# A four-layer gated block: stages that took 512 tokens twice now take 1024 tokens once

## The diff under test

`nc.Fori` and the barrier at its end are gone; all stages are written out once for 1024 tokens or twice for 512. Load, turning back, gelu FFN of layer 0, single head, dense experts, both linear stages and the last attention's output stage run once over eight tiles. The narrow q/k products and heads, and the whole of layer 2's wide attention with its FFNs, run for one half and then the other through a view of the same tiles (`half_view`). In the eight-tile stages banks are used again, under new semaphores (`moved`, `read`), and the dense experts' token weights are transposed and their biases added between experts instead of at the end. To make room, `ctx` and `cwT` lie in `kT`, the weights of layer 2's FFN in the space of the dense experts' `ew1`, and `x3` in `x`. Weights of layer 2 are fetched in other stages than before, and seven instead of five sets of expert weights early. Two masks are made on GpSimd. The amount of `keep_clock` matmuls in a norm stays.

```diff
+def half_view(c, h):
...
+    v.tiles = NT
+    v.x, v.u, v.y, v.stats, v.mv = (a[:, t, :] for a in (c.x, c.u, c.y, c.stats, c.mv))
+    v.rstd, v.msq, v.newton, v.scaled = (a[:, t] for a in (c.rstd, c.msq, c.newton, c.scaled))
+    v.xT, v.ctxT = c.xT[:, tok], c.ctxT[:, tok]
+    v.m_len, v.len_bias, v.m_key, v.m_full = c.m_len[:, b, :], c.len_bias[:, b, :], c.m_key[:, b, :], c.m_full[:, t, :]
+    v.vn, v.on = c.vn[:, t, :], c.oT[:, GN * h:GN * (h + 1), :]
+    return v
...
-    c.x = sb("x_res", [P, NT, D])
-    c.u = sb("u_res", [P, NT, D])
+    c.x = sb("x_res", [P, TILES, D])
+    c.u = sb("u_res", [P, TILES, D])
     c.y = sb("y_norm", [P, TILES, D])
-    c.xT = sb("xT", [P, TOK])
-    c.ctx = sb("ctx_tok", [P, NT, D])
-    c.ctxT = sb("ctxT", [P, TOK])
+    c.xT = sb("xT", [P, TILES * P])
+    c.ctxT = sb("ctxT", [P, TILES * P])
...
+    c.vn = c.v[:, :, :].rearrange("p t (a n) -> p (t a) n", a=2)
+    c.ctx = c.kT[:, 0:2, :].rearrange("p f (t n) -> p (f t) n", n=D)
+    c.cwT = c.kT[0:16, 2:4, :].rearrange("p f n -> p (f n)")
...
-    c.wff1 = sb("wff1", [P, FF])
-    c.wff2 = sb("wff2", [P, FF // P, D])
+    c.wff1 = c.ew1[:, 0:4, :].rearrange("p e n -> p (e n)")
+    c.wff2 = c.ew1[:, 4:8, :]
...
-    c.x3 = sb("x3", [P, TILES, D])
+    c.x3 = c.x
...
+            for h in range(HALVES):
+                at = slice(h * NT, (h + 1) * NT)
+                sp.dma_start(c.x[:, at, :], tokens[1][:, at, :]).then_inc(loaded_x, 16)
+                sp.dma_start(c.ctx[:, at, :], tokens[0][:, at, :]).then_inc(loaded_ctx, 16)
+            sp.dma_start(c.len_i[:, :], A["_lenS2"].partition_broadcast(P)).then_inc(loaded, 16)
+            sp.dma_start(c.mask_u8[:, :, :], A["mask_BxS_bf1"].partition_broadcast(P)).then_inc(loaded, 16)
             sp.dma_start(c.mask_i32[:, :, :],
-                         A["mask_Bx1xSxS2_if1"].rearrange("b a (t p) k -> p (b a t) k", p=P)[:, bass.ds(half * NT, NT), :]
-                         ).then_inc(loaded, 16)
+                         A["mask_Bx1xSxS2_if1"].rearrange("b a (t p) k -> p (b a t) k", p=P)).then_inc(loaded, 16)
...
+        @block.gpsimd
+        def _(pool):
+            pool.wait_ge(loaded, 48)
...
+            for t in range(TILES):
+                pe.wait_ge(loaded_ctx, 16 * HALVES)
+                pe.transpose(c.ps[t // NT][:, t % NT * P:(t % NT + 1) * P], c.ctx[:, t, :], c.ident[:, :]).then_inc(tr, 1)
+            pe.wait_ge(turned, HALVES)
             norm.pe(pe, c)
...
+    def __init__(self, w):
+        self.w, self.jobs = w, list(range(TILES))
...
-        for t in range(NT):
+        for t in range(c.tiles):
             pe.wait_ge(ready, t + 1)
-            pe.transpose(c.ps[6 + t // 2][:, (t % 2) * P:(t % 2 + 1) * P], y[:, t, :],
+            if t >= 4 and t % 2 == 0:
+                pe.wait_ge(self.moved, t // 2 - 1)
+            pe.transpose(c.ps[6 + t // 2 % 2][:, (t % 2) * P:(t % 2 + 1) * P], y[:, t, :],
                          c.ident[:, :]).then_inc(self.turned, 1)
...
+        n, nb = c.tiles, 6
...
+def turned_heads(c, groups, g, t):
+
+    f = groups * (t // NT) + g
+    return c.oT[:, f, t % NT * P:(t % NT + 1) * P]
...
+def out_tile(c, t):
+
+    return c.ps[t % 4][:, t // 4 * P:(t // 4 + 1) * P]
...
+            for i, (h, f) in enumerate(jobs):
+                if i >= 4:
+                    pe.wait_ge(act_done, i - 3)
+                if routed and i == 3:
+                    pe.wait_ge(taken, 1)
+                pe.matmul(c.ps[4 + f][:, :], w1[:, f * P:(f + 1) * P], c.xT[:, h * TOK:(h + 1) * TOK],
+                          start=True, stop=True).then_inc(up, 1)
+            for h in range(c.tiles // NT):
+                down(h)
...
+    jobs = [(e, h) for e in range(ne) for h in range(HALVES)]
+    turn_after, bias_after, add_after = 12, 16, 20
...
+            for i, (e, h) in enumerate(jobs):
+                if i + 1 < len(jobs):
+                    up_proj(i + 1)
+                if i == turn_after:
+                    pe.wait_ge(weighted, 1)
+                    for t in range(n):
+                        mm = pe.transpose(c.ps[t // NT][0:ne, t % NT * P:(t % NT + 1) * P], c.cw[:, t, :], c.ident[:, :])
+                    mm.then_inc(wt, 1)
+                if i == bias_after:
+                    pe.wait_ge(wtc, HALVES)
+                    for t in range(n):
+                        mm = pe.matmul(c.ps[t // NT][:, t % NT * P:(t % NT + 1) * P], c.cwT[:, t * P:(t + 1) * P], c.eb2[:, :],
+                                       start=True, stop=True)
+                    mm.then_inc(biased, 1)
+                pe.wait_ge(act_done, i + 1)
+                if i >= 4:
+                    pe.wait_ge(used, NT * (i - 3))
                 for t in range(NT):
-                    mm = pe.matmul(c.ps[4 + e % 4][:, t * P:(t + 1) * P], c.qT[:, e % 2, t * P:(t + 1) * P],
+                    mm = pe.matmul(c.ps[4 + i % 4][:, t * P:(t + 1) * P], c.qT[:, i % 2, t * P:(t + 1) * P],
                                    c.ew2[:, e, :], start=True, stop=True)
                 mm.then_inc(down, 1)
...
-            pe.wait_ge(weighted, 1)
-            for t in range(NT):
-                mm = pe.transpose(c.ps[1][0:ne, t * P:(t + 1) * P], c.cw[:, t, :], c.ident[:, :])
-            mm.then_inc(wt, 1)
-            pe.wait_ge(wtc, 1)
-            for t in range(NT):
-                mm = pe.matmul(c.ps[1][:, t * P:(t + 1) * P], c.cwT[:, t * P:(t + 1) * P], c.eb2[:, :],
-                               start=True, stop=True)
-            mm.then_inc(down, 1)
+            pe.wait_ge(used, NT * len(jobs))
             norm.pe(pe, c, idle=3)
...
-EARLY = 5
+EARLY = SLOTS
...
-        with nc.Fori(0, HALVES) as half:
-            stage_load(nc, c, A, half, Norm(c.x, "layer", values=Values(c.w0, GN * P, padded=True)))
-
-
-            stage_narrow_qkv(nc, c, c.w0q, c.w0r, None, awaited=[(c.constants, c.n_constants)],
-                             fetch=attention_loads(c, A, 0) + attention_loads(c, A, 1) + ff_loads(c, A, 0))
-            stage_narrow_heads(nc, c, lambda b: c.len_bias[:, b, :])
-            stage_turn_back(nc, c, GN, DK, c.gate[:, 0:1], Norm(c.x, "layer"))
-            stage_gelu_ffn(nc, c, c.w1_0, c.b1_0, c.w2_0, c.b2_0[:, :], c.x, lambda t: c.cw[:, t, 0:1],
-                           Norm(c.x, "layer"), routed=True)
-
-
-            stage_heads(nc, c, single_units(c), 1, float(D) ** -0.5)
-            stage_turn_back(nc, c, 1, P, c.gate[:, 1:2], Norm(c.x, "layer"))
-            stage_moe1(nc, c, Norm(c.x, "rms", c.nw[:, 0:1], inner=True, later=True), awaited=[(c.attn_loaded[0], 64)])
-
-
-
+
+
+        stage_load(nc, c, A, Norm(c.x, "layer", values=Values(c.w0)), fetch=attention_loads(c, A, 0))
+        for h, v in enumerate(halves):
+            stage_narrow_qkv(nc, v, c.w0q, c.w0r, None, awaited=[(c.constants, c.n_constants)] if h == 0 else ())
+            stage_narrow_heads(nc, v, lambda b: v.len_bias[:, b, :])
+        stage_turn_back(nc, c, GN, DK, c.gate[:, 0:1], Norm(c.x, "layer"))
+        stage_gelu_ffn(nc, c, c.w1_0, c.b1_0, c.w2_0, c.b2_0[:, :], c.x, lambda t: c.cw[:, t, 0:1],
+                       Norm(c.x, "layer"), routed=True)
+
+
+        stage_heads(nc, c, single_units(c), 1, float(D) ** -0.5)
+        stage_turn_back(nc, c, 1, P, c.gate[:, 1:2], Norm(c.x, "layer"))
+        stage_moe1(nc, c, Norm(c.x, "rms", c.nw[:, 0:1], inner=True, later=True), awaited=[(c.attn_loaded[0], 64)])
+
+
+        for h, v in enumerate(halves):
+            last = h == HALVES - 1
             for l in range(2):
                 for cross in range(2):
                     k = 2 * l + cross
-                    w = c.wa[:, cross, :]
+                    fetch = (ff_loads(c, A, l) + (attention_loads(c, A, 1) if h == 0 and l == 0 else []) if not cross else
+                             attention_loads(c, A, 2) if l == 0 else () if last else attention_loads(c, A, 0))
                     stage_wide_attention(
-                        nc, c, w, masked=not cross, bias=c.bo2[:, k, :],
-                        norm=Norm(c.u, "rms", c.nw[:, 2 * (cross + 1) + l:2 * (cross + 1) + l + 1], later=not cross),
-                        fetch={1: attention_loads(c, A, 2), 2: ff_loads(c, A, 1)}.get(k, ()),
-                        awaited=[(c.ff_loaded, 48 * (l + 1)) if cross else (c.attn_loaded[1], 64 * (l + 1))])
-                stage_gelu_ffn(nc, c, c.wff1, c.bff1[:, l, :], c.wff2, c.bff2[:, :], c.u, None,
-                               Norm(c.u, "rms", c.nw[:, 6:7] if l else c.nw[:, 1:2], later=True, root=l == 1),
-                               fetch=() if l else attention_loads(c, A, 3),
-                               awaited=() if l else [(c.attn_loaded[0], 128)])
-            stage_linear(nc, c, c.proj[:, :], c.projb[:, :], c.gate[:, 2:3], Norm(c.x, "layer", later=True))
-            stage_linear(nc, c, c.signT[:, :], None, c.gate[:, 6:7],
-                         Norm(c.x, "layer", values=Values(c.w3[:, 2, :], GN * P, padded=True)))
-
-
```

(139 more changed lines are left out.)

326 lines of the change are left out of this document (157 added, 169 removed).

## What the kernel has to compute

```python
# x, ctx: (4, 256, 128) f32, so 1024 tokens of width 128
x = x + tanh(g_xattn[0]) * L0_xattn(layernorm(x), ctx)   # 16 heads of width 8, keys masked by length
x = x + tanh(g_ffn[0])   * L0_ffn(layernorm(x))          # softmax router, expert 7 alone, gelu, 512 wide
x = x + tanh(g_xattn[1]) * L1_xattn(layernorm(x), ctx)   # one causal head of width 128
x = x + tanh(g_ffn[1])   * L1_ffn(layernorm(x))          # 15 experts + 1 shared, top 3, relu, all computed densely
x = x + tanh(g_xattn[2]) * L2_xattn(layernorm(x), ctx)   # 2 layers of: self attention, cross attention (16 heads
                                                         # of 64, rotary), gelu FFN; then rmsnorm and a projection
x = x + tanh(g_ffn[2])   * L2_ffn(layernorm(x))          # x @ sign(weight).T
x = x + tanh(g_xattn[3]) * L3_xattn(layernorm(x), ctx)   # 16 heads of width 8, biases, int mask
x = x + tanh(g_ffn[3])   * L3_ffn(layernorm(x))          # 8 experts, top 2, capacity 160, and a shared FFN
```

## The kernel as it stood

| | |
|---|---|
| time, median of 3 | 1410.75 us (1408.65 to 1411.94) |
| profiled execution: its time, span | 1410.23 us, 1408.2 us |
| TensorE matmuls (PE) | 1234.3 us, 88% of the span, 8471 instructions |
| VectorE (DVE) | 903.5 us, 64% |
| ScalarE (ACT) | 703.2 us, 50% |
| `keep_clock` matmuls (L607), part of PE | 97.2 us, 736 instructions |
| mean granted TensorE clock | 0.955 of full speed |
| moved by DMA | 42.68 MB, mean 30 GB/s |

### One profiled run, no edit

The page is one execution under the profiler, slowest core; times in us unless marked ns, Lnnn a source line. Parts: engine busy times, 40 slices in busy tenths (PEclk is TensorE's granted clock), DMA queues, the critical chain, the costliest instruction groups (busy, mean ns, idle before and its releaser), DMA issues. The chain is left out here.

```text
span 1408.2 us, 24452 instructions
## 1 busy us (share of the span) xinstructions
PE 1234.3 (88%) x8471; PEld 809.4 (57%) x8487; DVE 903.5 (64%) x2814; ACT 703.2 (50%) x1947; POOL 289.0 (21%) x590
## 2 busy tenths in 40 slices
PE   1888989999899899786888989999899999787895
PEld 1456646657557567443455746657657567444484
DVE  3655677676576775564664677677576775565631
ACT  0552357476377474253452357477377474353322
POOL 1000005135035052000000005225025053000245
PEclk9998999999999999898798999999999999899998
DMA  5400000100200000121400000100200000121143
GB/s 138 137 1 1 0 1 2 60 1 2 77 1 1 1 1 2 36 78 33 138 2 1 1 1 1 61 1 1 78 1 1 1 1 2 39 73 31 62 112 29
DMA packets 45948, 42.68 MB, mean 30 GB/s; under 512 B 3977, under 2 KB 37951, under 8 KB 45820
## 3 DMA queue, kind: packets, MB, share of 16 engines
q1 hardware_dynamic: 36092, 35.38, 8.0%
q0 software_dynamic: 3280, 2.44, 1.2%
q10 hardware_dynamic: 6448, 3.24, 0.9%
HBM read 38.08 MB, written 3.96 MB: 30 GB/s over the span
## 5 line engine op out<-in xcount | busy, mean ns | idle before, releaser
L1229 POOL TENSOR_SCALAR probsT<-probsT,pair_inv 128x256 f32<-128x256 f32 x256 | 117.7, 482 | 851.3 <-DVE pair_inv L1154 851.3
L1198 DVE TENSOR_REDUCE pair_neg_max<-bank 128x2 f32<-128x512 f32 x256 | 160.2, 683 | 41.9 <-PE bank L1042 41.8
L1160 DVE COPY probsT<-bank 128x512 f32<-128x512 f32 x192 | 127.6, 678 | 57.8 <-PE bank L1062 57.8
L1274 ACT ACTIVATE probsT<-bank,pair_neg_max 128x256 f32<-128x256 f32 x256 | 117.7, 485 | 36.5 <-DVE pair_neg_max L1198 36.5
L1274 ACT ACTIVATE roped<-bank,pair_neg_max 128x256 f32<-128x256 f32 x256 | 117.7, 485 | 36.5 <-DVE pair_neg_max L1198 36.5
L1229 POOL TENSOR_SCALAR roped<-roped,pair_inv 128x256 f32<-128x256 f32 x256 | 117.5, 483 | 79.6 <-DVE pair_inv L1154 79.6
L1042 PE MATMUL bank<-kT,qT 64*128 64x256 f32 x1024 | 130.7, 383 | 0.0
L1077 PE MATMUL bank<-probsT,v_tok 128*64 128x256 f32 x1024 | 124.6, 385 | 0.0
L1042 PEld LDWEIGHTS bank<-kT,qT 64*128 64x128 f32 x1024 | 95.5, 187 | 23.2 <-issue 7.1
L1109 PE MATMUL bank<-w_attn,xT 128*128 128x512 f32 x192 | 93.6, 615 | 11.0 <-PEq L1510 4.2
L934 DVE TENSOR_REDUCE neg_max_heads<-bank 128x2 f32<-128x512 f32 x128 | 79.5, 683 | 35.0 <-PE bank L858 34.5
(11 more groups left out here) (351 smaller groups left out, 2279.4 us busy)
## 6 DMA issues: line engine op xcount, KB each, us to landing
w_attn<-in_L_ffn_rg SPq DMA_DIRECT2D x9, 256.0 KB, 6.1
w_attn<-in_L_ffn_ru SPq DMA_DIRECT2D x9, 256.0 KB, 6.1
w_attn<-in_L_ffn_rd SPq DMA_DIRECT2D x9, 256.0 KB, 6.5
w_attn<-in_L_xattn_Wq SPq DMA_DIRECT2D x4, 512.0 KB, 3.9
w_attn<-in_L_xattn_Wk SPq DMA_DIRECT2D x4, 512.0 KB, 4.8
w_attn<-in_L_xattn_Wv SPq DMA_DIRECT2D x4, 512.0 KB, 6.0
w_attn<-in_L_xattn_Wo SPq DMA_DIRECT2D x4, 512.0 KB, 7.3
w_attn<-in_L_xattn_cWq SPq DMA_DIRECT2D x4, 512.0 KB, 5.8
```

Source lines behind the costliest of these rows:

```text
L1160: dve.tensor_copy(c.probsT[:, s, :], turn_bank(4 * k + s)[:, :]).then_inc(copied, 1)
L1198: dve.tensor_reduce(c.pair_nmx[:, i % 2, s, :], scores[s][:, :].rearrange("p (t k) -> p t k", t=QT), AX.X, ALU.max, negate=True).then_inc( ...
L1229: done = pool.tensor_scalar(p, p, c.pair_inv[:, k % 2, s, t:t + 1], 1.0, ALU.mult, ALU.mult)
L1274: ex = act.activation(probs(i, s)[:, t, :], scores[s][:, t * S:(t + 1) * S], ACT.Exp, bias=c.pair_nmx[:, i % 2, s, t:t + 1], accum_out=c.p ...
```

## On the chip

New time over old: 0.969, so faster.

The kernel after takes 1366.38 us (median; 1363.58 to 1367.58) against 1410.16 us: a ratio of 0.969 (95% interval 0.967 to 0.971), 43.8 us less. The profiled execution's span is 1364.8 us, 43.4 us less than before.

The account below looks back on a forecast made before the run. The bound was taken as a TensorE chain whose stages end in norms spent waiting for VectorE or running filler. Savings of 22, 17, 9 and 12 sum to 60 us off 1410.75: 1350 us, 8 in 10 between 1325 and 1378.

Parts of the forecast that it names:

- Between gelu FFN and dense experts: Stages from gelu FFN to dense experts: one pass's idle time and filler mostly go, bias step moved; 22 us saved.
- The boundary between the passes: From first pass's output stage to second pass's first query products: 29.0 us goes, an estimated 12 comes back, 17 saved.
- The linear stages: The linear stretch, which idles 3.8 of 23.0 us and pays two norms: 9 us saved.
- Turning back the narrow heads and the output stage: Turning back the narrow heads and the shared latency of the output stage: an estimated 12 us saved.
- Wide attention and narrow heads: The stages still run by halves, most of the span, should keep their time.
- Weight loads moved: Moved weight loads have tens of us before they are needed, so they were given no gain.
- The way to a slower kernel: Merged stages: longer VectorE chains under unchanged filler lower TensorE's clock, adding 87 us, about 1437 us; slower given 0.04.

## Afterwards

### Why the prediction was right in direction and mechanism, and 16 us too high in size

The main cause of the measured outcome, 43.8 us less (1410.2 to 1366.4 us), is that a stage over eight tiles pays its fixed part once where two stages over four tiles paid it twice. TensorE's counts show where this lies: 173 filler matmuls less are 23.6 us, and its idle time is 15.2 us less (6.9 of it the wait for the context), together 38.8 of 43.4 us of span. In a norm the filler covers VectorE's chain only in part. Behind the narrow heads, filler and the wait for VectorE together took 6.1 us over four tiles (3.87 and 2.24, second pass) and 9.9 us over eight (3.88 and 6.02). Twice 6.1 less 9.9 is 2.3 of the 2.9 us that were gained there. Two runs show the cause by undoing: with gelu FFN, single head and dense experts alone run by halves again the kernel took 1385.5 us, 19.1 us more, and with the load alone split again 1375.3 us, 8.9 us more. Taking the loop away without merging anything gained 2.0 us (1408.3 against 1410.3 us), so the loop was not the reason. What is left, 13.8 us, no run isolates. The traces show gains in the two linear stages (6.7), the output stage (5.5), turning back the narrow heads (2.9) and the first products of the experts (3.1, at a higher granted clock), and a loss in the wide attention (2.9). These do not add up exactly, because of the 8.9 us of the split load only 7.1 lie in the load.

Step by step:

- **Between gelu FFN and dense experts, 22 us.** The sum held: gelu FFN, single head, its turning back and dense experts fell from 154.6 to 132.5 us for both halves. It was counted as TensorE's idle time and filler of one pass, less 6 us for longer VectorE chains, plus 4 us for moving the experts' bias step out of their tail. The total is right in part by luck. Filler fell by 13.3 us (27.0 to 13.7), as counted, and idle time by 5.4 us (20.3 to 14.9), near the 4.3 that its 10.3 less 6 come to. But the bias step gave 0.3 us and not 4: from the third expert's up-projections to the end of the experts a pass took 35.6 us with that step in the tail and 35.5 us with it between experts. In its place the products took 3.4 us less (107.3 to 103.9), which was in no term. Part of that is not the merging's: with these stages run by halves again, the experts' first products were also 3.1 us shorter than before.
- **The boundary between the passes, 17 us.** This step failed. The prediction took 29.0 us, from the output products of one pass to the query products of the next, as time that goes. But 4.2 us of it are the tail of the output stage, and 5.2 us are K and first query products, which are still done for each half. The load itself was 19.6 us, and the one load stage grew by 10.6 us (17.8 to 28.4): 9.0 us net in the traces. Of these, 2.4 went with the loop alone, and splitting the load again cost 7.1 us in its own stretch. The growth had been estimated well, at 12 us with the output stage's tiles; the stretch had been cut wrongly.
- **The linear stages, 9 us.** They gave 6.7. The idle time of 3.8 us in a pass was taken as a gain, and it did not go: TensorE idled 7.5 us in both passes before and 7.1 us after, since with eight tiles it waits 4.0 us for VectorE before the transposes of the first stage (VectorE is busy 11.06 of its 13.22 us). What went is filler, 5.5 to 1.5 us, and 2.2 us of the other products; the granted clock was 0.70 and 0.76 before and is 0.83 after.
- **Turning back the narrow heads and the output stage, 12 us.** They gave 2.9 and 5.5. Both are paced by VectorE (busy 13.28 of 16.61 us and 21.15 of 25.14 us after), which needs about 0.8 us for each tile of the output stage (a reciprocal, a product, a bias: 651.38 to 652.20 us), so twice the tiles are nearly twice the time and little is shared.
- **Wide attention and narrow heads, no change.** The narrow heads kept their time (210.7 to 210.3 us with their q/k products). The wide attention lost 2.9 of 791.8 us, 1.1 in the first half and 1.8 in the second. At the first start TensorE has idled 3.1 us instead of 2.1 behind the experts' longer norm, and the same eight product instructions take 5.08 us (granted clock 0.72) where they took 3.67 (1.00):

```profile
177.04 3.67 PE L1109 MATMUL bank<-w_attn,xT 128*128 128x512 f32 x8 [2.09 <-PEq L1510]
812.76 5.37 PE L1109 MATMUL bank<-w_attn,xT 128*128 128x512 f32 x8 [2.08 <-PEq L1510]
```

```profile
296.03 5.08 PE L1136 MATMUL bank<-w_attn,xT 128*128 128x512 f32 x8 [3.09 <-PEq L1579]
```

In the second pass before, the second line, they took 5.37 us behind 2.08 us of idling, so the idle time just ahead does not settle it alone, and the cause of this loss stays open.
- **Weight loads moved, nothing.** This held: no wait of TensorE for a weight of layer 2 appears, though these loads now lie in other stages.
- **The way to a slower kernel, a lost clock.** This was the case that longer VectorE chains let the clock fall in the merged stages. The mechanism was real and its price far too high: the mean granted clock of the whole kernel even rose, from 0.955 to 0.963. With the filler of four merged norms lengthened until VectorE's chain was nearly covered, the kernel took 1363.1 us, 3.3 us less than the changed kernel by the medians (the intervals overlap), where the prediction had priced the lost clock at 87 us. The granted clock of the merged gelu FFN rose from 0.82 to 0.94. The Trainium skill, page "TensorE: Matmul & The Clock Gate", section "Part 1: The HAM clock gate (the 'warmup' mystery)", says that "the default state is throttled, and activity releases the throttle". The trace agrees: the same 16 router products took 3.55 us at a granted clock of 0.50 behind 6.02 us of idling, and 1.92 us at 1.00 behind 0.57 us.

Of the 16 us by which 60 was too much, the boundary is 8.0, turning back and output 3.6, the wide attention 2.9 and the linear stages 2.3; the narrow heads gave 0.5 back.

### What to carry to other kernels

Merging two runs of a stage is worth its fixed part, two times the short stage less the long one; read it per stage as filler, idle time and the steps whose cost does not depend on tiles, and expect little where the pacing engine works tile by tile. A wait for an engine that works tile by tile is not saved: over three norms it was 10.4 us before and after. When a stretch is priced as saved, cut it at the first instruction of work that stays: here the wrong cut put 9.4 us of work that stays into the gain. A filler sized for the short norm may want resizing with the tiles, which here was worth 3.3 us more by the medians, with overlapping intervals.

### What the runs showed of the hardware that was not expected

The loop on the engines was cheap: writing 1400 us of work out twice gained 2.0 us, 1.3 us of it the gap between the last VectorE instruction of one pass and the first load of the next (1.6 to 0.3 us). Issuing the context's load took 1.95 us in the loop's second pass and 0.50 us where it was written out; in the loop's first pass, by the same instruction, it took 0.44 us. So the address from the loop's register alone does not make that issue slow, and what did no run isolates.
